# Eight-core filtered leaky ReLU: the copies of a and of p change engines between ScalarE and VectorE

## The chip, the cores and the metric

The kernel runs on the 8 cores of one Trainium2 chip. The cores share nothing but memory bandwidth; each has 64 of the 512 channels and both images of each channel, 128 images in all. The metric is the device time of one execution in microseconds, that is the time of the slowest core. Cores 0 to 3 are one die, cores 4 to 7 the other.

## The reference

```python
# layer 0: a Fourier feature per channel is added
fourier = sin(einsum('oc,chw->ohw', W, coord) + b)
x = x + fourier
# layer 1: FIR up by 2, leaky ReLU, FIR down by 2, each separable in rows and columns
out = x + bias
out = _sep_upfirdn(out, up_filter * 2, 2, 1, UP_PAD)       # 256x256 -> 512x512
out = leaky_relu(out, 0.2) * sqrt(2)
out = _sep_upfirdn(out, down_filter, 1, 2, DOWN_PAD)       # 512x512 -> 256x256
```

The input x is (2, 512, 256, 256) in fp32, and so is the output.

## The kernel before

Every FIR pass is a product with a banded matrix on TensorE. An image is called m, and takes this way:

- x_sum: GpSimd adds the image and its sine (f_sb, made by VectorE, once per channel, that is once for two images).
- a: TensorE filters up along one axis into a_ps, 128x1024 fp32 in two banks of PSUM (`up_rows_first`, `up_rows_second`). A copy (`copy_a`) brings a_ps to a_sb.
- y: TensorE filters up along the other axis, from a_sb into y_ps, four banks (`up_cols`). ScalarE writes the positive part to z (`relu`, two calls of 128x1024 per image), VectorE then adds the linear part from y_ps (`leaky`, two calls). Only `leaky` gives y_ps free (z_made).
- p: TensorE filters down along one axis, from z into p_ps, two tiles of one bank (128x512) each (`down_rows`). Two copies (`copy_p`) bring p_ps0 and p_ps1 to p_rows.
- o: TensorE filters down along the other axis, from p_rows into p_ps1 (`down_cols`). ScalarE copies it to o_out (`copy_o`), and SyncE stores it once per channel.

PSUM is full: two banks of a, four of y, two of p. There is one a_ps, so `up_rows_first` of the next image waits for `copy_a`.

The order on TensorE is written out by hand in `step(m)`: first half of a(m+1), all of y(m), second half of a(m+1), o(m-2), p(m-1). Steps 0, 1 and 126 stand outside a loop, and the loop runs 31 times over four steps. Within a step TensorE waits for a_copied (L406), z_made of either half (L423), p_copied (L458), and, between the first and the second half of p, for o_copied (L453), since p_ps1 still holds the o of the image before.

The queues of the other engines are in order, and are written out as well. Before the change ScalarE does, for each m, relu(m,0), relu(m,1), copy_o(m-2), copy_p(m-1,0), copy_p(m-1,1). VectorE does copy_a(m+1), leaky(m,0), leaky(m,1) and then half of a channel's f. Ahead of its loop VectorE makes the band matrices: up_band, then f of channel 0, then down_band, f of channel 1, and only then copy_a(0). SyncE starts an x load when a_ps of the image that used its buffer is made, a load of f_rows when f_sb is made, and a store when p_ps of a later image is made.

Of the kernel before, what the change touches and what calls it, by code (L numbers as in the profile page):

```python
# [9 lines left out]
def filtered_lrelu_kernel(nc, x, W, b, bias, up_filter, down_filter, out):  # L10
# [8 lines left out]
    IMAGES = BATCH * C  # L19
# [29 lines left out]
    with ctx:  # L49
        def sb(name, shape, dt=f32):  # L50
            return ctx.enter_context(nc.sbuf_tensor(name, shape, dt))

        def pb(name, shape):
            return ctx.enter_context(nc.psum_tensor(name, shape, f32))

        def sem(name):
            return ctx.enter_context(nc.semaphore(name))
# [31 lines left out]
        a_sb = [sb(f"a_sb{i}", [P, HT, UP]) for i in range(2)]  # L89
        z = [sb(f"z{i}", [P, UT, UP]) for i in range(2)]  # L90
        p_rows = [sb(f"p_rows{i}", [P, UT, H]) for i in range(2)]

        a_ps = pb("a_ps", [P, HT, UP])
        y_ps = pb("y_ps", [P, UT, UP])

        p_ps = [pb(f"p_ps{i}", [P, 2, H]) for i in range(2)]
# [21 lines left out]
        a_made = sem("a_made")  # L118
        a_copied = sem("a_copied")
        y_half = [sem(f"y_half{i}") for i in range(2)]  # L120
        y_made = sem("y_made")
        relu_made = sem("relu_made")
        z_made = [sem(f"z_made{i}") for i in range(2)]
        p_made = sem("p_made")
        p_copied = sem("p_copied")
        o_made = sem("o_made")
# [4 lines left out]
        def reached(eng, s, count):  # L131
            if count > 0:
                eng.wait_ge(s, count)
# [85 lines left out]
        @block.scalar  # L219
        def _(act):  # L220
            act.wait_ge(angle_ready, 1)
            nc.scalar.activation(trig[:, :], angle[:, :], ACT.Sin).then_inc(trig_ready, 1)  # L222
            act.wait_ge(angle_rows_ready, 1)
            nc.scalar.activation(trig_rows[:, :, :, :].rearrange("p q t c -> p (q t c)"),  # L224
                                 angle_rows[:, :, :, :].rearrange("p q t c -> p (q t c)"), ACT.Sin).then_inc(trig_rows_ready, 1)

            def relu(m, i):

                act.wait_ge(y_made, 2 * m + i + 1)
                reached(act, p_made, 2 * (m - 1))  # L230
                nc.scalar.activation(z[m % 2][:, 2 * i:2 * i + 2, :], y_ps[:, 2 * i:2 * i + 2, :], ACT.Relu,  # L231
                                     scale=GAIN * (1.0 - SLOPE)).then_inc(relu_made, 1)

            def copy_p(m, i):
                act.wait_ge(p_made, 2 * m + i + 1)
                reached(act, o_made, m - 1)
                nc.scalar.copy(p_rows[m % 2][:, 2 * i:2 * i + 2, :], p_ps[i][:, :, :]).then_inc(p_copied, 1)  # L237

            def copy_o(m):
                c, n = divmod(m, BATCH)  # L240

                act.wait_ge(o_made, m + 1)
                reached(act, o_stored[c % 2], 16 * (c // 2))
                nc.scalar.copy(o_out[c % 2][:, n, :, :], p_ps[1][:, :, :]).then_inc(  # L244
                    o_copied if m < IMAGES - 1 else last_o_copied, 1)

            for m in range(IMAGES):
                relu(m, 0)
                relu(m, 1)
                if m >= 2:  # L250
                    copy_o(m - 2)
                if m >= 1:
                    copy_p(m - 1, 0)
                    copy_p(m - 1, 1)
            copy_o(IMAGES - 2)
            copy_p(IMAGES - 1, 0)
            copy_p(IMAGES - 1, 1)
            copy_o(IMAGES - 1)

        @block.vector  # L260
        def _(dve):
# [65 lines left out]
            def f_first(c):  # L327
                dve.wait_ge(f_rows_loaded[c % 2], 16 * (c // 2) + 16)
                reached(dve, f_made, c)
                for t in range(HT):  # L330
                    last = nc.vector.tensor_scalar(f_part[:, t, :], f_rows[c % 2][:, 0, :], trig_rows[:, 0, t, c:c + 1],  # L331
                                                   bias_wide[:, c:c + 1], ALU.mult, ALU.add)
                last.then_inc(f_part_made, 1)

            def f_second(c):
                dve.wait_ge(f_part_made, c + 1)

                reached(dve, a_made, 2 * (c - 2) + 2)
                for t in range(HT):
                    last = nc.vector.scalar_tensor_tensor(f_sb[c % 2][:, t, :], f_rows[c % 2][:, 1, :],  # L340
                                                          trig_rows[:, 1, t, c:c + 1], f_part[:, t, :],
                                                          ALU.mult, ALU.add)
                last.then_inc(f_made, 1)

            def copy_a(m):

                dve.wait_ge(a_made, m + 1)
                reached(dve, y_made, 2 * (m - 1))
                nc.vector.tensor_copy(a_sb[m % 2][:, :, :], a_ps[:, :, :]).then_inc(a_copied, 1)  # L349

            def leaky(m, i):

                dve.wait_ge(relu_made, 2 * m + i + 1)
                banks = z[m % 2][:, 2 * i:2 * i + 2, :]
                nc.vector.scalar_tensor_tensor(banks, y_ps[:, 2 * i:2 * i + 2, :], GAIN * SLOPE, banks,  # L355
                                               ALU.mult, ALU.add).then_inc(z_made[i], 1)
# [5 lines left out]
            band_of_down()  # L362
            f_first(1)
            f_second(1)
            copy_a(0)
            for m in range(IMAGES):
                c, n = divmod(m, BATCH)
                if m + 1 < IMAGES:
                    copy_a(m + 1)
                leaky(m, 0)  # L370
                leaky(m, 1)
                if c + 2 < C:
                    if n == 0:
                        f_first(c + 2)
                    else:
                        f_second(c + 2)

        @block.tensor
        def _(pe):
# [118 lines left out]
def build_program(shapes):  # L498

    nc = bass.Bass("TRN2", target_bir_lowering=False)  # L500
    args = [nc.dram_tensor(f"in_{name}_dram", shape, mybir.dt.from_np(dtype), kind="ExternalInput").ap()
            for name, (shape, dtype) in shapes.items()]
    out = nc.dram_tensor("out_dram", shapes["x"][0], mybir.dt.float32, kind="ExternalOutput").ap()
    filtered_lrelu_kernel(nc, *args, out)
    return nc
# [20 lines left out]
```

## Time and profile before

| | |
|---|---|
| median of 3 runs | 841.4 us (839.39 to 841.44) |
| the profiled execution | 840.6 us |
| its span on the slowest core (core 2) | 839.1 us |
| spans of all cores | 833.4 to 839.1 us |
| TensorE busy | 794.9 us, 95% of the span |
| VectorE busy | 552.6 us, 66% |
| ScalarE busy | 475.1 us, 57% |
| GpSimd busy | 164.9 us, 20% |

TensorE's share is above nine tenths in every slice but the first two and the last, so the table is to be read as one saturated engine and three with room. In the chain that ended last TensorE has 93% of the span. The busy shares of VectorE and ScalarE don't say what a move between them costs; for that one reads in the order of time which of their instructions is done just before TensorE goes on.

### The profile page before, as it was taken

The numbers are of one execution on the slowest core, as the hardware profiler recorded it, in microseconds if no ns is written. First come the engines' busy times: TensorE is split into PE (matmuls) and PEld (weight loads), VectorE is DVE, ScalarE is ACT, GpSimd is POOL, SyncE is SP. The second block draws the span as 40 slices with busy tenths as digits, with TensorE's granted clock in tenths as the row PEclk, the third lists the DMA queues.
The fourth block names the chain that finished last, engine by engine and source line by source line (L and its number), as shares of the span: only waits on it lengthen the run. The fifth ranks groups of instructions, "written<-read, shape, count | busy, mean of one in ns | idle before, by whom it ended". The sixth has DMA issues, their size and how long they took to land.

```text
span 839.1 us, 42479 instructions; the slowest of 8 cores (833.4 to 839.1 us)
## 1 busy us (share of the span) xinstructions
PE 794.9 (95%) x18432; PEld 761.8 (91%) x18432; DVE 552.6 (66%) x683; ACT 475.1 (57%) x643; POOL 164.9 (20%) x139
## 2 busy tenths in 40 slices
PE   0398999999999999999999999999999999999997
PEld 0388999999999999999999999999999999999996
DVE  4564767667676766767667676676767667676662
ACT  1044556565665656656565665656556565565654
POOL 0212122112212212211221221222122122112210
PEclk9999999999999999999999999999999999999999
DMA  3233554554544544645644634544653653544602
GB/s 68 64 71 91 100 121 106 111 101 108 105 100 115 112 102 103 118 102 97 119 102 96 121 109 107 100 112 101 101 118 103 104 113 108 106 100 110 102 28 75
DMA packets 86059, 84.60 MB, mean 101 GB/s; under 512 B 3840, under 2 KB 86016, under 8 KB 86016
## 3 DMA queue, kind: packets, MB, share of 16 engines
q1 hardware_dynamic: 86016, 84.17, 46.9%
q14 instruction: 34, 0.28, 0.2%
q8 instruction: 9, 0.15, 0.1%
HBM read 50.48 MB, written 33.69 MB: 100 GB/s over the span
## 4 chain that ended last, share of the span: by engine, by line
PE 93%; DMA 2%; DVE 2%; ACT 1%; issue 1%; SPq 0%; DVEq 0%; ACTq 0%
PE p_ps L439 48%; PE y_ps L386 28%; PE a_ps L386 17%; DMA f_rows<-trig_dram 1%; ACT z L231 1%; DMA trig_dram<-trig 1%; DVE down_band L320 1%; DVE z L355 0%; ACT o_out L244 0%; DMA w_cols<-in_W_dram 0%; DVE f_part L331 0%; ACT L222 0%; ACT p_rows L237 0%; DVE a_sb L349 0%; DVE f_sb L340 0%
## 5 line engine op out<-in xcount | busy, mean ns | idle before, releaser
L231 ACT ACTIVATE z<-y_ps 128x1024 f32<-128x1024 f32 x256 | 248.2, 1021 | 216.2 <-PE y_ps L386 216.2
L349 DVE COPY a_sb<-a_ps 128x1024 f32<-128x1024 f32 x128 | 156.7, 1224 | 257.5 <-PE a_ps L386 257.5
L355 DVE SCALAR_TENSOR_TENSOR z<-y_ps,z 128x1024 f32<-128x1024 f32 x256 | 300.1, 1214 | 2.6 <-ACT z L231 2.6
L439 PE MATMUL p_ps<-down_band,z 128*64 128x67 f32 (+1 forms) x8192 | 287.2, 225 | 3.8 <-issue 3.1
L216 POOL TENSOR_TENSOR x_sum<-x_raw,f_sb 128x512 f32<-128x512 f32 x128 | 163.0, 1273 | 642.7 <-DVE f_sb L340 610.5
L439 PEld LDWEIGHTS p_ps<-down_band,z 128*64 128x64 f32 x8192 | 270.0, 137 | 10.2 <-issue 4.5
L386 PE MATMUL y_ps<-up_band,a_sb 64*128 64x133 f32 (+1 forms) x4096 | 262.3, 278 | 0.8 <-DVE z L355 0.8
L386 PEld LDWEIGHTS y_ps<-up_band,a_sb 64*128 64x128 f32 x4096 | 251.3, 189 | 1.7 <-issue 1.3
L237 ACT COPY p_rows<-p_ps 128x512 f32<-128x512 f32 x256 | 150.1, 586 | 117.3 <-PE p_ps L439 117.0
L386 PE MATMUL a_ps<-up_band,x_sum 64*128 64x138 f32 (+1 forms) x2048 | 176.6, 291 | 33.8 <-POOL x_sum L216 27.2
L386 PEld LDWEIGHTS a_ps<-up_band,x_sum 64*128 64x128 f32 x2048 | 140.7, 188 | 43.2 <-issue 34.5
L439 PE MATMUL p_ps<-down_band,p_rows 128*64 128x67 f32 (+1 forms) x4096 | 150.3, 226 | 1.8 <-ACT p_rows L237 1.8
L439 PEld LDWEIGHTS p_ps<-down_band,p_rows 128*64 128x64 f32 x4096 | 132.5, 137 | 17.9 <-issue 2.0
L244 ACT COPY o_out<-p_ps 128x512 f32<-128x512 f32 x128 | 75.1, 586 | 13.7 <-PE p_ps L439 3.7
L340 DVE SCALAR_TENSOR_TENSOR f_sb<-f_rows,trig_rows,f_part 128x256 f32<-128x256 f32 x128 | 55.7, 476 | 0.2
L331 DVE TENSOR_SCALAR f_part<-f_rows,trig_rows,bias_wide 128x256 f32<-128x256 f32 x128 | 46.5, 404 | 2.8 <-DMA f_rows<-trig_dram 2.8
L320 DVE SCALAR_TENSOR_TENSOR down_band<-down_ones,down_taps,down_band 128x72 f32<-128x72 f32 x11 | 5.0, 452 | 1.1
L222 ACT ACT_TABLE_LOAD x1 | 1.3, 1283 | 6.6 <-DVE angle L274 6.6
L305 DVE SCALAR_TENSOR_TENSOR up_band<-up_ones,up_taps,up_band 128x138 f32<-128x138 f32 x11 | 4.0, 362 | 1.6 <-DVE up_band L305 0.5
L224 ACT ACTIVATE trig_rows<-angle_rows 128x256 f32<-128x256 f32 x1 | 0.4, 416 | 6.8 <-DVE angle_rows L274 6.8
L288 DVE SCALAR_TENSOR_TENSOR phase_rows<-w_wide,coord_rows,b_wide 128x64 f32<-128x64 f32 x2 | 0.5, 282 | 5.4 <-DMA bias_wide<-in_bias_dram 5.4
L283 DVE TENSOR_SCALAR phase<-coord,w_cols,cols_offset 128x256 f32<-128x256 f32 x1 | 0.4, 411 | 1.8 <-DMA w_cols<-in_W_dram 1.8
(28 smaller groups left out, 7.8 us busy)
## 6 DMA issues: line engine op xcount, KB each, us to landing
x_raw<-in_x_dram SPq DMA_DIRECT2D x64, 512.0 KB, 5.6
out_dram<-o_out SPq DMA_DIRECT2D x64, 512.0 KB, 3.2
f_rows<-trig_dram SPq DMA_DIRECT2D x64, 256.0 KB, 7.8
trig_dram<-trig SPq DMA_DIRECT2D x1, 128.0 KB, 5.3
w_wide<-in_W_dram SPq DMA_DIRECT2D x1, 64.0 KB, 4.9
w_cols<-in_W_dram SPq DMA_DIRECT2D x2, 0.5 KB, 2.0
b_wide<-in_b_dram SPq DMA_DIRECT2D x1, 32.0 KB, 5.7
bias_wide<-in_bias_dram SPq DMA_DIRECT2D x1, 32.0 KB, 7.9
```

What stands on the lines that cost most here:

```text
L216: nc.gpsimd.tensor_tensor(x_sum[m % SUMS][:, :, :], x_raw[c % X_BUFFERS][:, n, :, :], f_sb[c % 2][:, :, :], ALU.add).then_inc(x_summed, 1)
L231: nc.scalar.activation(z[m % 2][:, 2 * i:2 * i + 2, :], y_ps[:, 2 * i:2 * i + 2, :], ACT.Relu, scale=GAIN * (1.0 - SLOPE)).then_inc(relu_m ...
L237: nc.scalar.copy(p_rows[m % 2][:, 2 * i:2 * i + 2, :], p_ps[i][:, :, :]).then_inc(p_copied, 1)
L244: nc.scalar.copy(o_out[c % 2][:, n, :, :], p_ps[1][:, :, :]).then_inc(o_copied if m < IMAGES - 1 else last_o_copied, 1)
L305: step = nc.vector.scalar_tensor_tensor(up_band[:, :], diagonal, up_taps[:, tap:tap + 1], up_band[:, :], ALU.mult, ALU.add)
L320: step = nc.vector.scalar_tensor_tensor(down_band[:, :], diagonal, down_taps[:, tap:tap + 1], down_band[:, :], ALU.mult, ALU.add)
L331: last = nc.vector.tensor_scalar(f_part[:, t, :], f_rows[c % 2][:, 0, :], trig_rows[:, 0, t, c:c + 1], bias_wide[:, c:c + 1], ALU.mult, AL ...
L340: last = nc.vector.scalar_tensor_tensor(f_sb[c % 2][:, t, :], f_rows[c % 2][:, 1, :], trig_rows[:, 1, t, c:c + 1], f_part[:, t, :], ALU.mu ...
L349: nc.vector.tensor_copy(a_sb[m % 2][:, :, :], a_ps[:, :, :]).then_inc(a_copied, 1)
L355: nc.vector.scalar_tensor_tensor(banks, y_ps[:, 2 * i:2 * i + 2, :], GAIN * SLOPE, banks, ALU.mult, ALU.add).then_inc(z_made[i], 1)
L386: return nc.tensor.matmul(bank[:, lo:hi], data[rows, g // 2, cols], up_band[rows, start:start + hi - lo], start=first, stop=True, skip_gro ...
L439: last = nc.tensor.matmul(bank[half * HALF:(half + 1) * HALF, j, lo:hi], data[:, k, col:col + HALF], down_band[:, start:start + hi - lo], ...
```

## The change

`copy_a` goes from VectorE to ScalarE, and the two `copy_p` go from ScalarE to VectorE. Shapes, buffers, semaphores and the whole order of TensorE stay. On ScalarE copy_a(0) stands ahead of the loop, and copy_a(m+1) behind relu(m,·) and copy_o(m-2). On VectorE the two copies of p(m-1) stand behind leaky(m,·) and ahead of the part of f.

```diff
-            def copy_p(m, i):
-                act.wait_ge(p_made, 2 * m + i + 1)
-                reached(act, o_made, m - 1)
-                nc.scalar.copy(p_rows[m % 2][:, 2 * i:2 * i + 2, :], p_ps[i][:, :, :]).then_inc(p_copied, 1)
+            def copy_a(m):
+
+                act.wait_ge(a_made, m + 1)
+                reached(act, y_made, 2 * (m - 1))
+                nc.scalar.copy(a_sb[m % 2][:, :, :], a_ps[:, :, :]).then_inc(a_copied, 1)
...
+            copy_a(0)
             for m in range(IMAGES):
                 relu(m, 0)
                 relu(m, 1)
                 if m >= 2:
                     copy_o(m - 2)
-                if m >= 1:
-                    copy_p(m - 1, 0)
-                    copy_p(m - 1, 1)
+                if m + 1 < IMAGES:
+                    copy_a(m + 1)
             copy_o(IMAGES - 2)
-            copy_p(IMAGES - 1, 0)
-            copy_p(IMAGES - 1, 1)
             copy_o(IMAGES - 1)
...
-            def copy_a(m):
-
-                dve.wait_ge(a_made, m + 1)
-                reached(dve, y_made, 2 * (m - 1))
-                nc.vector.tensor_copy(a_sb[m % 2][:, :, :], a_ps[:, :, :]).then_inc(a_copied, 1)
+            def copy_p(m, i):
+                dve.wait_ge(p_made, 2 * m + i + 1)
+                reached(dve, o_made, m - 1)
+                nc.vector.tensor_copy(p_rows[m % 2][:, 2 * i:2 * i + 2, :], p_ps[i][:, :, :]).then_inc(p_copied, 1)
...
-            copy_a(0)
             for m in range(IMAGES):
                 c, n = divmod(m, BATCH)
-                if m + 1 < IMAGES:
-                    copy_a(m + 1)
                 leaky(m, 0)
                 leaky(m, 1)
+                if m >= 1:
+                    copy_p(m - 1, 0)
+                    copy_p(m - 1, 1)
...
+            copy_p(IMAGES - 1, 0)
+            copy_p(IMAGES - 1, 1)
```

The start of ScalarE's queue, images 0 to 2, before (z0 and z1 are the two buffers of z, and so on; "waits" are the semaphores ahead of the row):

```order
L224 ACTIVATE trig_rows<-angle_rows 128x256 [waits angle_rows_ready]
L231 ACTIVATE z0<-y_ps 128x1024 [waits y_made] x2
L231 ACTIVATE z1<-y_ps 128x1024 [waits y_made] x2
L237 COPY p_rows0<-p_ps0 128x512 [waits p_made]
L237 COPY p_rows0<-p_ps1 128x512 [waits p_made]
L231 ACTIVATE z0<-y_ps 128x1024 [waits y_made,p_made] x2
L244 COPY o_out0<-p_ps1 128x512 [waits o_made]
L237 COPY p_rows1<-p_ps0 128x512 [waits p_made]
L237 COPY p_rows1<-p_ps1 128x512 [waits p_made]
```

and after:

```order
L224 ACTIVATE trig_rows<-angle_rows 128x256 [waits angle_rows_ready]
L238 COPY a_sb0<-a_ps 128x1024 [waits a_made]
L231 ACTIVATE z0<-y_ps 128x1024 [waits y_made] x2
L238 COPY a_sb1<-a_ps 128x1024 [waits a_made]
L231 ACTIVATE z1<-y_ps 128x1024 [waits y_made] x2
L238 COPY a_sb0<-a_ps 128x1024 [waits a_made,y_made]
L231 ACTIVATE z0<-y_ps 128x1024 [waits y_made,p_made] x2
L245 COPY o_out0<-p_ps1 128x512 [waits o_made]
L238 COPY a_sb1<-a_ps 128x1024 [waits a_made,y_made]
```

The first copy of a now follows the sines directly, each later one follows two relus and, from the third image on, a copy of o.

VectorE's queue from the last preparations on, before:

```order
L320 SCALAR_TENSOR_TENSOR down_band<-down_ones,down_taps,down_band 128x72 [waits setup_step] x11
L331 TENSOR_SCALAR f_part<-f_rows1,trig_rows,bias_wide 128x256 [waits f_rows_loaded1,f_made]
L331 TENSOR_SCALAR f_part<-f_rows1,trig_rows,bias_wide 128x256
L340 SCALAR_TENSOR_TENSOR f_sb1<-f_rows1,trig_rows,f_part 128x256 [waits f_part_made]
L340 SCALAR_TENSOR_TENSOR f_sb1<-f_rows1,trig_rows,f_part 128x256
L349 COPY a_sb0<-a_ps 128x1024 [waits a_made]
L349 COPY a_sb1<-a_ps 128x1024 [waits a_made]
L355 SCALAR_TENSOR_TENSOR z0<-y_ps,z0 128x1024 [waits relu_made] x2
```

and after, from the same f on:

```order
L339 SCALAR_TENSOR_TENSOR f_sb1<-f_rows1,trig_rows,f_part 128x256 [waits f_part_made]
L339 SCALAR_TENSOR_TENSOR f_sb1<-f_rows1,trig_rows,f_part 128x256
L353 SCALAR_TENSOR_TENSOR z0<-y_ps,z0 128x1024 [waits relu_made] x2
L330 TENSOR_SCALAR f_part<-f_rows0,trig_rows,bias_wide 128x256 [waits f_rows_loaded0,f_made]
L330 TENSOR_SCALAR f_part<-f_rows0,trig_rows,bias_wide 128x256
L353 SCALAR_TENSOR_TENSOR z1<-y_ps,z1 128x1024 [waits relu_made] x2
L347 COPY p_rows0<-p_ps0 128x512 [waits p_made]
L347 COPY p_rows0<-p_ps1 128x512 [waits p_made]
```

No copy of a is left on VectorE: leaky follows f directly, and the copies of p follow leaky.

## Rows read from the trace of the kernel before

**Rows 1.** Cores, two of eight: span and mean granted TensorE clock.

```profile
core 2: 839.1 us, clock 0.995
core 6: 833.4 us, clock 1.000
```

**Rows 2.** Waits of core 2: waiter, releaser, total us, times, longest.

```profile
PE a_ps L386 <- POOL x_sum L216: 27.2, 1, 27.2
...
PE a_ps L386 <- DVE a_sb L349: 6.4, 2, 4.9
```

**Rows 3.** Half of the loop: stretch, length, busy us by engine, granted clock.

```profile
413.00:820.00 407.00, 406.52 (x9526) 390.18 (x9526) 275.87 (x326) 244.68 (x331) 83.52 (x66) 1.00 0.49 103
```

**Rows 4.** Timeline of the first steps: start, us, engine, line; idle before, releaser.

```profile
25.91 6.01 DVE L320 SCALAR_TENSOR_TENSOR down_band<-down_ones,down_taps,down_band 128x72 f32<-128x72 f32 x11
...
28.61 1.28 PE L386 MATMUL a_ps<-up_band,x_sum 64*128 64x133 f32 x8
...
33.76 1.26 POOL L216 TENSOR_TENSOR x_sum<-x_raw,f_sb 128x512 f32<-128x512 f32 x1 [5.49 <-DVE f_sb L340]
...
34.83 1.28 PE L386 MATMUL a_ps<-up_band,x_sum 64*128 64x133 f32 x8 [4.94 <-DVE a_sb L349]
...
38.91 1.94 ACT L231 ACTIVATE z<-y_ps 128x1024 f32<-128x1024 f32 x2 [23.37 <-PE y_ps L386]
...
40.01 1.22 DVE L349 COPY a_sb<-a_ps 128x1024 f32<-128x1024 f32 x1 [5.32 <-PE a_ps L386]
...
41.38 0.73 PE L386 MATMUL a_ps<-up_band,x_sum 64*128 64x133 f32 x8 [1.48 <-DVE a_sb L349]
...
42.51 3.85 PE L386 MATMUL y_ps<-up_band,a_sb 64*128 64x133 f32 x32 [0.40 <-DVE z L355]
...
45.91 1.94 ACT L231 ACTIVATE z<-y_ps 128x1024 f32<-128x1024 f32 x2 [5.06 <-PE y_ps L386]
...
48.81 0.73 PE L386 MATMUL a_ps<-up_band,x_sum 64*128 64x133 f32 x8
...
50.63 1.66 PE L386 MATMUL y_ps<-up_band,a_sb 64*128 64x133 f32 x24 [0.40 <-DVE z L355]
```

**Rows 5.** Groups of ScalarE: count, busy us, mean ns of one, idle before.

```profile
L231 ACT ACTIVATE z<-y_ps 128x1024 f32<-128x1024 f32 x256 | 248.2, 1021 | 216.2 <-PE y_ps L386 216.2
...
L237 ACT COPY p_rows<-p_ps 128x512 f32<-128x512 f32 x256 | 150.1, 586 | 117.3 <-PE p_ps L439 117.0
```

**Rows 6.** Timeline of one step in the loop.

```profile
405.29 2.01 PE L386 MATMUL y_ps<-up_band,a_sb 64*128 64x133 f32 x32
...
407.95 1.22 DVE L349 COPY a_sb<-a_ps 128x1024 f32<-128x1024 f32 x1 [2.02 <-PE a_ps L386]
...
408.70 2.23 PE L439 MATMUL p_ps<-down_band,z 128*64 128x67 f32 x64
409.03 0.58 ACT L244 COPY o_out<-p_ps 128x512 f32<-128x512 f32 x1
409.10 2.35 DVE L355 SCALAR_TENSOR_TENSOR z<-y_ps,z 128x1024 f32<-128x1024 f32 x2
...
410.86 0.73 PE L386 MATMUL a_ps<-up_band,x_sum 64*128 64x133 f32 x8
```

**Rows 7.** Timeline of the last images, behind the loop.

```profile
822.99 2.38 PE L386 MATMUL y_ps<-up_band,a_sb 64*128 64x133 f32 x32
...
826.19 2.35 DVE L355 SCALAR_TENSOR_TENSOR z<-y_ps,z 128x1024 f32<-128x1024 f32 x2 [2.62 <-ACT z L231]
...
829.67 1.18 PE L439 MATMUL p_ps<-down_band,p_rows 128*64 128x67 f32 x32 [0.88 <-ACT p_rows L237]
```

**Rows 8.** Stretch of 4 us on core 2, then core 6; third number from the end: clock.

```profile
42.00:46.00 4.00, 3.60 (x32) 3.38 (x32) 2.14 (x4) 0.09 (x1) 0.00 (x0) 0.57 0.66 140
...
42.00:46.00 4.00, 3.59 (x66) 3.31 (x68) 2.21 (x4) 1.56 (x2) 0.00 (x0) 1.00 0.52 75
```

**Rows 9.** Timeline: TensorE idle in the first pass of the loop, nothing to wait for.

```profile
76.08 2.61 PE L439 MATMUL p_ps<-down_band,z 128*64 128x70 f32 x49 [2.37 <-issue]
```

## The prediction

> **What bounds the kernel now.** I read the cores first. The spans run from 833.4 us (core 6) to 839.1 us (core 2) [rows 1], and the metric is the last of them. Then the busy times of a long stretch of the loop: between 413 and 820 us TensorE is busy 406.52 of 407.00 us at the full clock, VectorE 275.87 and ScalarE 244.68 [rows 3]. Nothing that only moves vector work can make this stretch shorter by more than half a microsecond; it can make it longer if TensorE comes to wait. So the gain, if there is one, lies ahead of the loop and behind it, and the loss, if there is one, lies in the loop, 125 times over. The list of waits says where TensorE waits at all: once 27.2 us for the first x_sum, which the change does not touch, and twice, 6.4 us together, for the copy of a [rows 2]. The timeline shows both of these, 4.94 and 1.48 us, in the first two steps, with two waits of 0.40 us for leaky close behind [rows 4]. These four places and the last images are what I work out.
>
> **A constant that is used throughout.** The copy of a that starts at 40.01 ends at 41.23 and TensorE's first product behind it starts at 41.38 [rows 4]: 0.15 us from the end of a copy to the first product. I take the same for a copy by ScalarE, and 0.15 us from the last product to a copy.
>
> **The price of copy_a on ScalarE.** The trace has no such copy. ScalarE's relu, of the same shape and also from PSUM to SBUF, takes 1021 ns, its copy of half the shape 586 ns [rows 5]. Lower bound 1.02 us, upper bound twice 586 ns, 1.17 us; I take 1.02, since the relu has the very shape, and a copy does no more per element. Two relus on end take 1.94 us [rows 4], 0.10 less than twice 1.021, so an instruction of ScalarE that has nothing to wait for starts 0.10 us before the one ahead ends. The Trainium skill (VectorE: DVE Perf Modes, The TRN2 errata) gives ScalarE 172 cycles plus one per element from PSUM, an estimate of 1.00 us here, and the half copy of the trace, 586 ns against 570 by that rule, agrees within 3%.
>
> **The price of copy_p on VectorE.** VectorE's copy of twice the size took 1.22 us [rows 6]. Half of it, 0.61, is the lower bound; with a fixed part it is more. ScalarE's two sizes differ by 0.435 us for 512 elements and so have a fixed part of 0.15; the same fixed part here gives 0.69. I take 0.70 and 0.80 as the upper bound, 0.11 more than ScalarE's.
>
> **Part 1, copy_a(0).** Its input is complete at 28.61 + 1.28 = 29.89 us [rows 4]. VectorE is then in the 6.01 us of the down band, followed by f of channel 1, and gets to it only in time for TensorE to go on at 34.83 [rows 4]. ScalarE has nothing to do from the sines to the first relu at 38.91 after an idle time of 23.37 us [rows 4]. There the copy runs from 30.04 to 31.06, TensorE goes on at 31.21: **3.62 us less**. What is late next? The x_sum of image 1 is there, as it comes from the same f as image 0. That of image 2 is made from 33.76 to 35.02 [rows 4] and is wanted at 41.38 - 3.62 = 37.76. leaky(0,0) needs VectorE from 38.91 - 3.62 + 1.02 = 36.3 on, and VectorE is through with f by the time x_sum of image 2 starts, 33.76. So nothing takes the place of this wait.
>
> **Part 2, copy_a(1).** In the times of before: a(1) is complete at 39.9, VectorE copied at once, and TensorE went on at 41.38 [rows 4]. ScalarE has its two relus until 38.91 + 1.94 = 40.85, copies from 40.75 to 41.77, and TensorE goes on at 41.92: **0.55 us more** (0.55 to 0.80 by the bounds).
>
> **Part 3, leaky no longer behind copy_a.** leaky(0,0) can start at 39.95 and not at 41.2. Its wait of 0.40 us at 42.51 goes, and so does that of leaky(1,1) at 50.63 [rows 4]: **0.80 us less**. In step 1 copy_a(2) follows relus that end at 45.91 + 1.94 = 47.85, ends at 48.77 and lets TensorE go at 48.92, where it went on at 48.81 [rows 4]: **0.11 us more** (up to 0.36).
>
> Sum of the first steps: -3.62 + 0.55 - 0.80 + 0.11 = **-3.76 us**.
>
> **Part 4, the loop.** In a step of the loop TensorE wants the copied a_ps at 410.86. Before, copy_a runs from 407.95 to 409.17, a cover of 1.5 us. Now it stands behind copy_o on ScalarE, which runs from 409.03 to 409.61 and has to wait for the products of o [rows 6]. The copy then goes from 409.51 to 410.53, TensorE could go on at 410.68, and wants to at 410.86: 0.18 us of cover are left. That is thin, but the start and the end of it hang on the same TensorE, step after step, so it does not drift. Cost in the loop: **0**. copy_o itself, for which the second half of p waits, stands where it stood. VectorE now does leaky(m,0) at 408.1 and leaky(m,1) until 410.5 (before: until 409.10 + 2.35 = 411.45 [rows 6]), then the copies of p, 410.5 to 411.9, the second of them released by the products that end at 410.93. p_rows is wanted by the o products of the next step, which come about 1 us ahead of 408.70 and again a step later; a step is 6.15 us (9526 products in 407 us [rows 3], 144 in a step), so at about 413.8, a cover of 1.9 us. f, behind the copies, comes some 0.5 us later and has a step to spare. The SyncE queue sees only f_made move by that, and its loads are made a step and more ahead.
>
> **Part 5, the last images.** up_cols(127) takes 2.38 us at 822.99 where the same 32 products take 2.01 in the loop [rows 6], as it waits for leaky(126,1) [rows 7]. That goes: 0.37 less. But p(126) is then copied by VectorE, whose last two leaky end at 826.19 + 2.35 = 828.54 [rows 7], less 0.37: 828.17. Its copies then run to 829.5, TensorE starts the o products at 829.65 and not at 829.67 [rows 7]. The last copy of p costs 0.11 more. Sum: **+0.1 us** (-0.2 to +0.4).
>
> **The sum** is -3.76 + 0 + 0.1, about -3.6 us. The profiled execution took 840.6 us (span 839.1 and 1.5 around it); it lies 0.8 below the median of the three runs, 841.4. 840.6 - 3.6 = **837.0 us**. A measurement of this kernel can tell about 0.3%, 2.5 us, from no change, so the gain is visible but not by much.
>
> **Rival A: TensorE comes to wait in the loop; slower.** One mechanism: copy_a(m+1) ends too late behind copy_o. It decides from an end of the copy at 410.71, which is 410.86 less 0.15. If ScalarE starts it only when copy_o has ended, at 409.61, and it takes 1.17, it ends at 410.78, and each step loses 0.07 us: 125 x 0.07 = 8.8, less the 3.6, so 845.8 us. With the 1.22 us that VectorE took for the shape [rows 6] it is 0.12 per step, 852 us. For it: the cover is the thinnest number of this text. Against it: all four of relu, copy, overlap and release have rows, and each would have to be at its bad end. Chance 0.08.
>
> **Rival B: the gain at the start is eaten; no change.** The start has costs that differ from core to core. On core 2 the granted clock is 0.57 from 42 to 46 us, mostly the lower level of 1.2 GHz, and 32 products stand there where core 6, at 1.00, that is 2.4 GHz, did 66 [rows 8]; what core 2's TensorE had just before were the waits of 1.48 and 0.40 us. The 32 products of y took 3.85 us there [rows 4] and 2.01 in the loop [rows 6]: such a fall costs 1.8. The new wait of part 2 is 1.48 + 0.55 = 2.03 us in one piece, so cores that escaped, as core 6, may now fall. Besides, the first pass of the loop has idle times without a cause in the profile, 2.37 us at one place on core 2 [rows 9], and these may come out longer when TensorE is there earlier. One of both on the slowest core gives 837.0 + 1.8 to 837.0 + 3, 839 to 840 us; both with the spread of the runs, 841.4. Chance 0.19.
>
> **Rival C: more than the sum; faster still.** The first products keep the pace of the lower level: 8 of them take 1.28 us at 28.61 and again at 34.83, and 0.73 at 41.38 [rows 4]. With the idle time ahead of 34.83 cut from 4.94 to 1.3 us TensorE is nearly without a break from 27 us on, and the clock may rise within step 0 instead of at its end: y(0) lies between 34.83 + 1.28 = 36.1 and 39.3 (the second half of a(1), 0.6 us, ends at 39.9), 3.2 us at least, and would take the 2.01 of the loop [rows 6]. That is 1.2 to 1.5 less, 835.5 us. The Trainium skill (TensorE: Matmul & The Clock Gate, The HAM clock gate) says that activity releases the throttle and that the point varies from run to run with the phase in which the first product falls; by that rule the rise is a draw, and it may come with the earlier start or not. Chance 0.10.
>
> **Chances.** The sum as worked out 0.63, rival A 0.08, rival B 0.19, rival C 0.10. Of the first, one tenth or so falls inside the 2.5 us through the spread of the runs, 839.39 to 841.44. Faster by over 0.3% (below 838.9): 0.57 + 0.04 of B + 0.10 = 0.71. Within 0.3%: 0.06 + 0.14 of B = 0.20. Slower by over 0.3%: 0.08, and 0.01 of B, 0.09. The range leaves out A and the ends of B and C: 834.5 to 841.0.
>
> **What would show it.** Part 1: TensorE's wait of 4.94 us is about 1.3, the first relus start near 35.3. Part 2: its second wait is about 2.0 and is put down to ScalarE's copy. Part 3: no wait of TensorE for leaky in the first three steps. Part 4: TensorE busy all but 0.5 us of 407 in the loop, copy_a at 1.02 us, starting 0.5 us after copy_o starts. Part 5: the last wait for p_rows about 1.0 us, and put down to VectorE. The prediction is wrong if ScalarE's copy takes more than about 1.2 us, if TensorE's busy share in the loop falls, or if the clock falls on more cores than before.

## The result and the profile after

| | before | after |
|---|---|---|
| median of 7 runs each, taken in turn | 839.39 us (838.66 to 841.44) | 836.86 us (833.59 to 840.68) |
| ratio | | 0.9961, 95% interval 0.9942 to 0.9980 |
| span of the slowest core in the profiled execution | 839.1 us (core 2) | 832.1 us (core 6) |
| spans of all cores | 833.4 to 839.1 us | 823.9 to 832.1 us |

The kernel became 0.4% faster. By the ratio that is about 3.3 us, and the interval reaches from 1.7 to 4.9 us; the two medians in the table differ by 2.5 us, which lies inside it. The two spans differ by 7.0 us, more than that. They are two executions on other cores: TensorE's first product stands at 27.19 us on core 2 of before and at 23.66 us on core 6 of after, 3.5 us apart, and this wait for the first x_sum has nothing to do with the change. So I count from the first product.

The timeline of the changed kernel, core 6, first steps (columns as in [rows 4]):

```profile
22.38 6.03 DVE L319 SCALAR_TENSOR_TENSOR down_band<-down_ones,down_taps,down_band 128x72 f32<-128x72 f32 x11
...
23.66 2.71 PE L386 MATMUL a_ps<-up_band,x_sum 64*128 64x133 f32 x16 [23.66 <-POOL x_sum L216]
...
26.46 1.01 ACT L238 COPY a_sb<-a_ps 128x1024 f32<-128x1024 f32 x1 [11.72 <-PE a_ps L386]
...
27.62 1.27 PE L386 MATMUL a_ps<-up_band,x_sum 64*128 64x133 f32 x8 [1.25 <-ACT a_sb L238]
...
31.48 1.94 ACT L231 ACTIVATE z<-y_ps 128x1024 f32<-128x1024 f32 x2 [4.01 <-PE y_ps L386]
...
33.31 1.02 ACT L238 COPY a_sb<-a_ps 128x1024 f32<-128x1024 f32 x1
...
34.47 1.27 PE L386 MATMUL a_ps<-up_band,x_sum 64*128 64x133 f32 x8 [2.16 <-ACT a_sb L238]
...
35.51 3.18 PE L386 MATMUL y_ps<-up_band,a_sb 64*128 64x133 f32 x32
...
39.08 2.13 PE L439 MATMUL p_ps<-down_band,z 128*64 128x67 f32 x64
...
41.31 0.73 PE L386 MATMUL a_ps<-up_band,x_sum 64*128 64x133 f32 x8
...
44.07 0.66 PE L386 MATMUL a_ps<-up_band,x_sum 64*128 64x133 f32 x8
```

ScalarE now copies the first a while VectorE is still in the down band. TensorE's idle time ahead of the second a is 1.25 us, where it was 4.94 [rows 4]. The next one, 1.48 before, is 2.16 and ScalarE's, because its copy starts only when two relus are through. The two waits of 0.40 us for leaky are gone. From the first product to the start of step 2 it was 48.81 - 27.19 = 21.62 us on core 2 of before; now it is 41.31 - 23.66 = 17.65 us: 3.97 us less. From there to the end of the span the two traces differ little, 839.1 - 48.81 = 790.3 us before and 832.1 - 41.31 = 790.8 after.

The waits of TensorE on core 6 after:

```profile
PE p_ps L439 <- issue: 5.3, 3, 2.4
PE a_ps L386 <- ACT a_sb L238: 3.4, 2, 2.2
PE p_ps L439 <- DVE p_rows L347: 2.1, 2, 1.1
...
PE p_ps L439 <- ACT o_out L245: 1.1, 5, 0.2
```

The 6.4 us for the copy of a [rows 2] have become 3.4. A step of the loop, same core, same columns:

```profile
406.83 1.17 PE L439 MATMUL p_ps<-down_band,p_rows 128*64 128x67 f32 x32
...
407.84 2.23 PE L439 MATMUL p_ps<-down_band,z 128*64 128x67 f32 x64
408.17 0.59 ACT L245 COPY o_out<-p_ps 128x512 f32<-128x512 f32 x1
408.65 1.02 ACT L238 COPY a_sb<-a_ps 128x1024 f32<-128x1024 f32 x1
409.55 1.39 DVE L347 COPY p_rows<-p_ps 128x512 f32<-128x512 f32 x2
410.00 0.73 PE L386 MATMUL a_ps<-up_band,x_sum 64*128 64x133 f32 x8
```

The same part of a step before is in [rows 6]. copy_a ends at 409.67, TensorE goes on at 410.00; with the 0.15 us from a copy to a product, 0.18 us of cover are left. The stretch of the loop, beside [rows 3] (length, then busy us of TensorE, its weight loads, VectorE, ScalarE and GpSimd, then the clock):

```profile
413.00:820.00 407.00, 406.38 (x9554) 390.25 (x9553) 286.97 (x392) 228.92 (x267) 81.62 (x64) 1.00 0.51 101
```

TensorE is as busy as before, and a step, from one first half of a to the next, takes 6.14 us in both. VectorE has 11 us more to do, ScalarE 16 less. The prices of the two copies, from the groups of after:

```profile
L347 DVE COPY p_rows<-p_ps 128x512 f32<-128x512 f32 x256 | 174.9, 686 | 13.1 <-PE p_ps L439 10.4
...
L238 ACT COPY a_sb<-a_ps 128x1024 f32<-128x1024 f32 x128 | 130.4, 1019 | 11.7 <-PE a_ps L386 11.7
```

And the last images, to be read beside [rows 7]:

```profile
815.63 2.12 PE L386 MATMUL y_ps<-up_band,a_sb 64*128 64x133 f32 x32
...
820.85 1.28 DVE L347 COPY p_rows<-p_ps 128x512 f32<-128x512 f32 x2
...
822.27 1.18 PE L439 MATMUL p_ps<-down_band,p_rows 128*64 128x67 f32 x32 [1.08 <-DVE p_rows L347]
```

y takes 2.12 us where it took 2.38, since it no longer waits for leaky; the products of o wait 1.08 us for VectorE's copy where they waited 0.88 for ScalarE's. From the start of y to these products it was 829.67 - 822.99 = 6.68 us and is 822.27 - 815.63 = 6.64. The products of o of the last image wait 1.01 us for their p_rows, 0.88 before.

### The profile page after: what moved, and what is told of

It is laid out like the page before. It is cut to its first block, busy times and chain, and to the rows that moved or that the text cites. A ratio compares the mean times of both kernels' runs of the same rounds, so it can differ in the third digit from the quotient of the medians.

```text
span 832.1 us, 42479 instructions; the slowest of 8 cores (823.9 to 832.1 us)
## 1 busy us (share of the span) xinstructions
PE 791.9 (95%) x18432; PEld 759.5 (91%) x18432; DVE 572.6 (69%) x811; ACT 442.7 (53%) x515; POOL 165.1 (20%) x139
## 4 chain that ended last, share of the span: by engine, by line
PE 93%; ACT 2%; issue 2%; DMA 2%; DVE 1%; POOL 0%; SPq 0%; ACTq 0%; DVEq 0%; POOLq 0%
PE p_ps L439 47%; PE y_ps L386 28%; PE a_ps L386 17%; ACT z L231 1%; DMA f_rows<-trig_dram 1%; DMA trig_dram<-trig 1%; ACT o_out L245 0%; DMA w_cols<-in_W_dram 0%; ACT a_sb L238 0%; DVE p_rows L347 0%; ACT L222 0%; POOL x_sum L216 0%; DVE z L353 0%; DVE f_part L330 0%; DVE f_sb L339 0%
## 5 line engine op out<-in xcount | busy, mean ns | idle before, releaser
L347 DVE COPY p_rows<-p_ps 128x512 f32<-128x512 f32 x256 | 174.9, 686 | 13.1 <-PE p_ps L439 10.4
L238 ACT COPY a_sb<-a_ps 128x1024 f32<-128x1024 f32 x128 | 130.4, 1019 | 11.7 <-PE a_ps L386 11.7
```

The source lines that it names most:

```text
L238: nc.scalar.copy(a_sb[m % 2][:, :, :], a_ps[:, :, :]).then_inc(a_copied, 1)
L347: nc.vector.tensor_copy(p_rows[m % 2][:, 2 * i:2 * i + 2, :], p_ps[i][:, :, :]).then_inc(p_copied, 1)
```

## The experiments

**The first copy alone.** Only copy_a(0) goes to ScalarE.

```diff
--- before
+            act.wait_ge(a_made, 1)
+            nc.scalar.copy(a_sb[0][:, :, :], a_ps[:, :, :]).then_inc(a_copied, 1)
             for m in range(IMAGES):
                 relu(m, 0)
...
             f_second(1)
-            copy_a(0)
```

> The kernel of before, but copy_a(0) alone is done by ScalarE, ahead of its loop; all other copies stay where they were before the change. Theory (the gain is the first copy of a, which stood behind the down band and f of channel 1 on VectorE): TensorE's idle time of 4.94 us becomes 1.25, its next waits of 1.48 and 0.40 us stay, the loop and the end stay, and the time falls by 3.6 us of 839.4, ratio about 0.9957. Rival (the gain comes from leaky, which no longer stands behind copy_a on VectorE): ratio 0.999 to 1.000, as leaky still stands behind it here.

Measured: 836.44 us against 839.96, ratio 0.9954, interval 0.9936 to 0.9972: 2.4 to 5.4 us less. TensorE on its core 3, timeline:

```profile
25.00 2.70 PE L387 MATMUL a_ps<-up_band,x_sum 64*128 64x133 f32 x16 [25.00 <-POOL x_sum L216]
...
28.95 1.27 PE L387 MATMUL a_ps<-up_band,x_sum 64*128 64x133 f32 x8 [1.25 <-ACT a_sb L248]
...
35.45 0.73 PE L387 MATMUL a_ps<-up_band,x_sum 64*128 64x133 f32 x8 [1.48 <-DVE a_sb L351]
...
36.58 3.83 PE L387 MATMUL y_ps<-up_band,a_sb 64*128 64x133 f32 x32 [0.40 <-DVE z L357]
...
42.86 0.73 PE L387 MATMUL a_ps<-up_band,x_sum 64*128 64x133 f32 x8
```

One moved instruction brings 1.25 in place of 4.94, with the waits of 1.48 and 0.40 untouched. From the first product to step 2 it is 42.86 - 25.00 = 17.86 us, 3.76 less than before. By the times this alone brings as much as the whole change; whether the rest brings anything is asked next.

**All but the first copy.** copy_a(0) stays on VectorE, the rest is as changed.

```diff
--- after
-            copy_a(0)
             for m in range(IMAGES):
                 relu(m, 0)
...
             f_second(1)
+            dve.wait_ge(a_made, 1)
+            nc.vector.tensor_copy(a_sb[0][:, :, :], a_ps[:, :, :]).then_inc(a_copied, 1)
             for m in range(IMAGES):
```

> The changed kernel, but copy_a(0) is done by VectorE at its old place behind f of channel 1; all later copies of a are ScalarE's and all copies of p VectorE's. Theory: the rest of the change sums to +0.55 (copy_a(1) behind two relus), -0.80 (leaky earlier), +0.11 (copy_a(2)) and +0.10 (the end), that is 0.0 us; ratio 0.999 to 1.001, TensorE's idle time of 4.94 us is back, then one of about 2.0. Rival (leaky carries the gain): the time falls by 2 us or more, ratio under 0.998.

Measured: 837.60 us against 839.96, ratio 0.9983, interval 0.9966 to 1.0000: 1.4 us less, and the interval holds both nothing and 2.9 us. The timeline of its core 2 is sharper:

```profile
25.69 1.28 PE L387 MATMUL a_ps<-up_band,x_sum 64*128 64x133 f32 x8 [25.69 <-POOL x_sum L216]
...
33.33 1.28 PE L387 MATMUL a_ps<-up_band,x_sum 64*128 64x133 f32 x8 [4.94 <-DVE a_sb L363]
...
40.23 1.28 PE L387 MATMUL a_ps<-up_band,x_sum 64*128 64x133 f32 x8 [2.16 <-ACT a_sb L238]
...
47.10 0.73 PE L387 MATMUL a_ps<-up_band,x_sum 64*128 64x133 f32 x8
```

47.10 - 25.69 = 21.41 us, 0.21 less than before; the wait of 4.94 is back. On these four cores the two parts add up: 3.76 + 0.21 = 3.97, what the whole change brought to this point. All four had the same kind of start, with one fall of the clock in it, but they are one core of each run, and step 2 is not the end of it: the second wait for leaky lies behind its start. The first copy of o comes in step 2, behind all waits of the first steps. Its start, counted from TensorE's first product, in the traces of all eight cores:

| | median of 8 cores | lowest and highest |
|---|---|---|
| before | 26.83 us | 25.07 and 27.60 |
| first copy alone | 23.64 us | 21.53 and 24.39 |
| all but the first copy | 25.24 us | 24.16 and 25.70 |
| the whole change | 21.97 us | 20.47 and 22.27 |

Here the first copy brings 3.2 us and the rest 1.6 us, together 4.8 of the 4.9 of the whole change. So copy_a(0) is the larger part of the gain, about two thirds, but not all of it; the 1.6 us agree with the 1.4 us of this run's time. How much the clock has in single differences is not shown, since it fell at the start on six cores of before, of after and of the first run, and on four of this one.

**How much cover copy_a has.** copy_a on ScalarE in four and in eight pieces, to make it longer.

```diff
--- after
-                nc.scalar.copy(a_sb[m % 2][:, :, :], a_ps[:, :, :]).then_inc(a_copied, 1)
+                for t in range(HT):
+                    for first in range(0, UP, 256):        # 128 for eight pieces
+                        last = nc.scalar.copy(a_sb[m % 2][:, t, first:first + 256], a_ps[:, t, first:first + 256])
+                last.then_inc(a_copied, 1)
```

> The changed kernel, copy_a as four copies of 128x256 on ScalarE instead of one of 128x1024. A piece should take 0.15 + 0.21 = 0.36 us and start 0.10 before the one ahead ends: 1.15 us in all, 0.13 later than one copy. Theory (0.18 us of cover stand in the loop behind copy_a): no loss in the loop, TensorE busy in all but 0.6 us of 407, time within 1 us of the changed kernel. Rival (the cover is thinner, and the measured gain is short of the sum because TensorE already waits a little): at least 0.05 us per step, 6 us and more over the changed kernel.

> The changed kernel, copy_a as eight copies of 128x128 on ScalarE. A piece should take 0.15 + 0.11 = 0.26 us: 8 x 0.26 - 7 x 0.10 = 1.38 us, 0.36 later than one copy. Theory (cover of 0.18 us): each step of the loop loses 0.18 us, 125 x 0.18 = 22 us, and TensorE waits for a_sb in every step. If the wait for o_copied and not the one for a_copied sets the loop whatever copy_a takes, nothing is lost.

Measured: four pieces 835.31 us, eight pieces 865.35 us, one run each beside a before of 839.96, so that their times tell a loss only from several us on; the steps in the traces are sharper. The timeline of the loop, four pieces on core 7:

```profile
405.35 0.73 PE L389 MATMUL a_ps<-up_band,x_sum 64*128 64x133 f32 x8
...
410.13 1.21 ACT L240 COPY a_sb<-a_ps 128x256 f32<-128x256 f32 x4
...
411.49 0.73 PE L389 MATMUL a_ps<-up_band,x_sum 64*128 64x133 f32 x8
```

and eight pieces on core 2:

```profile
405.96 0.73 PE L389 MATMUL a_ps<-up_band,x_sum 64*128 64x133 f32 x8 [0.18 <-ACT a_sb L240]
...
410.74 1.46 ACT L240 COPY a_sb<-a_ps 128x128 f32<-128x128 f32 x8
...
412.35 0.39 PE L389 MATMUL a_ps<-up_band,x_sum 64*128 64x133 f32 x2 [0.18 <-ACT a_sb L240]
```

A copy of 1.21 us, 0.19 longer, costs nothing: the step is 6.14 us, and the copy ends at 411.34, just 0.15 ahead of the product. A copy of 1.46 us, 0.44 longer, stretches the step to 412.35 - 405.96 = 6.39 us, 0.25 more. So the cover is 0.44 - 0.25 = 0.19 us, where the prediction had 0.18. What goes beyond it is paid in every step: 125 x 0.25 = 31 us, and the one run is 28 us above the changed kernel. Rival A's mechanism exists, with the deciding point that was given for it; the change stays on the near side. The expected 22 us for eight pieces were short because the pieces took 1.46 us in all, not 1.38.

**The other order on ScalarE.**

```diff
--- after
+                if m + 1 < IMAGES:
+                    copy_a(m + 1)
                 if m >= 2:
                     copy_o(m - 2)
-                if m + 1 < IMAGES:
-                    copy_a(m + 1)
```

> The changed kernel with one change of order on ScalarE: copy_a(m+1) ahead of copy_o(m-2) instead of behind it. Theory (TensorE is held in every step by copy_o, which ends at 409.61 and lets the second half of p go at 409.76): copy_a then runs from 408.85 to 409.87, copy_o from 409.77 to 410.35, the second half of p starts at 410.50, 0.74 us later: 125 x 0.74 = 92 us more, about 929 us. Rival (copy_o has slack, and the thing to keep early is copy_a): under 10 us more.

Measured: 925.2 us, one run. TensorE's waits on core 3:

```profile
PE p_ps L439 <- ACT o_out L245: 81.7, 125, 0.7
```

That is a wait in every step for copy_o, 92 us expected and 88 found (925.2 - 836.9). Of the two, copy_o must come first, at the price of the cover of copy_a.

**The two waits of copy_o.** The run above says that TensorE is held by copy_o if it comes late. In the step of the changed kernel shown above the products of o end at 406.83 + 1.17 = 408.00 and the copy of o starts at 408.17. Two semaphores are read in a row between them, o_made first, then o_stored, which was reached long ago.

```diff
--- after
                 c, n = divmod(m, BATCH)
-                act.wait_ge(o_made, m + 1)
                 reached(act, o_stored[c % 2], 16 * (c // 2))
+                act.wait_ge(o_made, m + 1)
```

> The changed kernel; copy_o takes its two waits in the other order, o_stored (long reached) first and o_made last. Theory: copy_o starts 0.16 us after the last product of o, and one of two semaphore reads in a row, 0.055 us, is taken off a path on which TensorE stands in every step; a step of the loop falls from 6.137 to about 6.08 us, the time by 6 to 7 us below the changed kernel, ratio to before about 0.988 to 0.989. Rival (the step is TensorE's own work, and the start of the second half of p is not held): no change against the changed kernel, ratio 0.996.

Measured: 827.35 us (826.12 to 828.47) against 839.47, ratio 0.9857, interval 0.9834 to 0.9880. The timeline of core 1, two steps:

```profile
404.59 2.18 PE L439 MATMUL p_ps<-down_band,z 128*64 128x67 f32 x64
...
406.70 0.73 PE L386 MATMUL a_ps<-up_band,x_sum 64*128 64x133 f32 x8
...
410.68 2.18 PE L439 MATMUL p_ps<-down_band,z 128*64 128x67 f32 x64
...
412.79 0.39 PE L386 MATMUL a_ps<-up_band,x_sum 64*128 64x133 f32 x2
```

The 64 products of p take 2.18 us where they took 2.23 [rows 6], and 2.13 where no copy of o stands between their halves (39.08 in the first steps above). The step is 6.09 us where it was 6.14; the median of all steps in the traces goes from 6.137 to 6.083. That is 0.054 us in each of 125 steps, 6.8 us; the ratios give 8.7 us, with some 2.5 us of noise either way. And yet the view that the prediction trusted shows next to nothing of it:

```profile
413.00:820.00 407.00, 404.38 (x9598) 390.96 (x9598) 285.55 (x394) 226.81 (x264) 81.53 (x64) 1.00 0.56 102
```

TensorE's busy time goes from 406.38 to 404.38 us, though 44 more products stand in the same stretch. A product's record lasts some 220 ns, and one starts about every 30 ns, so a pause of 0.1 us between two of them lies wholly under the record of the first. The starts show it: between the two halves of p, where TensorE waits for copy_o, the next product starts 0.156 us behind the last one in the loops of before and after (medians), and 0.102 us behind it here.

**The same for all waits of this kind.**

```diff
--- the kernel of the run before
-                act.wait_ge(y_made, 2 * m + i + 1)
                 reached(act, p_made, 2 * (m - 1))
+                act.wait_ge(y_made, 2 * m + i + 1)
...
-                dve.wait_ge(p_made, 2 * m + i + 1)
                 reached(dve, o_made, m - 1)
+                dve.wait_ge(p_made, 2 * m + i + 1)
```

> As the run before (o_made last), and the same order for relu (p_made first, y_made last) and the copies of p (o_made first, p_made last). Theory: relu and the copies of p are not what TensorE waits for in the loop, so the loop stays as in the run before; behind the loop two relus, two copies of p and copy_o stand on the path, so 0.1 to 0.3 us less. If relu(m,1) is what now holds copy_o, a step gets up to 0.03 us shorter, 4 us in all.

Measured: 827.46 us, ratio 0.9872, interval 0.9837 to 0.9907: the same as the run before, and so is the median step, 6.083 us. relu and the copies of p are covered in the loop; the 0.1 to 0.3 us expected behind it are too small for the times to show.

**The two waits in the kernel of before.** The diff of copy_o from above, applied to the kernel of before.

> The kernel of before with only the two waits of copy_o in the other order. Theory: this step saving does not hang on who copies a and p; a step falls by 0.055 us here too, 6 to 7 us less than before, ratio about 0.992. Rival (it needs the change, as leaky or copy_a on VectorE is the next thing late): less than 2 us.

Measured: 833.68 us against 839.47, ratio 0.9932, interval 0.9910 to 0.9955: 5.8 us. The median step falls to 6.082 us here, as much as in the changed kernel, so the saving in the loop does not hang on the change. The times don't show it as sharply: 0.9932 x 0.9961 = 0.9893 lies just outside the interval of both together, 0.9857 (0.9834 to 0.9880), though the product itself is uncertain by about 0.003.

**A third wait, already reached.**

```diff
--- after
                 act.wait_ge(o_made, m + 1)
                 reached(act, o_stored[c % 2], 16 * (c // 2))
+                reached(act, y_made, 2 * m)
```

> The changed kernel with a third wait in copy_o, behind the two it has: y_made of the same image, reached long before. Theory (each further semaphore read behind o_made costs 0.055 us on the path by which TensorE gets to the second half of p): the step of the loop goes from 6.137 to 6.19 us, the time by 6 to 7 us up from the changed kernel, to about 843. Rival (the gain of the other order came from o_stored itself, not from the number of reads behind o_made): step and time as in the changed kernel.

Measured: 843.44 us against 839.62, ratio 1.0044, interval 1.0011 to 1.0078. The timeline of its core 7:

```profile
405.52 1.17 PE L440 MATMUL p_ps<-down_band,p_rows 128*64 128x67 f32 x32
...
408.74 0.73 PE L387 MATMUL a_ps<-up_band,x_sum 64*128 64x133 f32 x8
...
411.71 1.18 PE L440 MATMUL p_ps<-down_band,p_rows 128*64 128x67 f32 x32
```

From one set of products of o to the next it is 411.71 - 405.52 = 6.19 us, against 6.14 with one semaphore read behind o_made and 6.09 with none. A semaphore of another kind, y_made, costs as much as o_stored did: it is the number of reads behind o_made that costs, 0.05 us each, not o_stored itself.

## Why the prediction was right, and where it was not

The forecast was 837.0 us, measured were 836.86. The absolute agreement owes something to luck: the forecast started from the 840.6 us of one execution, and the kernel of before came out at 839.39 in the same runs as the change. The difference is what counts: -3.6 us predicted, -3.3 measured (-1.7 to -4.9). The mechanism was right in its main part, the first copy of a, and in the loop. The gain through leaky was sized too small, which the times are too coarse to show and the traces do show.

- **The constant** of 0.15 us: 26.46 + 1.01 = 27.47 to 27.62 by ScalarE, 0.15. Right.
- **The prices**: copy_a 1.02 predicted, 1.019 measured; copy_p 0.70 predicted, 0.686 measured. VectorE's fixed part, 2 x 0.686 - 1.22 = 0.15 us, is ScalarE's.
- **Part 1**, -3.62: 7.64 us from the first product to the second a before (34.83 - 27.19), 3.96 after (27.62 - 23.66), -3.68. The run with the first copy alone shows that this is the larger part of the gain.
- **Part 2**, +0.55 with a bound of 0.80: the wait went from 1.48 to 2.16, +0.68. The size was off by 0.13. The copy follows the relus, so what counts is how soon the second half of a starts behind the first relu. That is 39.27 - 38.91 = 0.36 us on core 2 of before and 31.67 - 31.48 = 0.19 on core 6 of after, where y(0) took 3.19 us and not 3.57. The same 2.16 came out in the second experiment.
- **Part 3**, -0.80 + 0.11: no wait for leaky is left, and the copy of a(2) lets TensorE go at 41.31, 0.10 after the 39.08 + 2.13 at which the products of p end in that trace. The direction was right, the size was not. The prediction took each wait for leaky at the 0.40 us of idle time that the profile lists, but the last records cover part of a wait, as in the loop. From the first to the second half of a, step 2 of before took 52.09 - 48.81 = 3.28 us on core 2, and 3.28 to 3.30 on all eight, where a step of the loop takes 2.41: 0.87 lost, for one listed 0.40. The two products on either side of that wait start 0.67 us apart, where 0.07 is usual there, and the rest is in shorter pauses that no list of waits has.

```profile
52.09 0.66 PE L386 MATMUL a_ps<-up_band,x_sum 64*128 64x133 f32 x8
```

  After, it is 44.07 - 41.31 = 2.76 us on core 6 and 2.38 to 2.48 on the other seven. Where the clock did not fall, step 1 shows it too: 3.72 us on core 3 of before and 2.38 on core 3 of after. With parts 1 and 2 the prediction had 3.76 us less for the first steps; up to the first copy of o it was 4.9 us less, by the medians of eight cores. The times show 3.3 us, and 4.9 is the end of their interval.
- **Part 4**, 0 in the loop: right, and its cover of 0.18 us was measured as 0.19 by making the copy longer.
- **Part 5**, +0.1 us for the end: 6.64 against 6.68 up to the products of o of image 126, and 1.01 us of wait instead of 0.88 at the last ones: -0.04 + 0.13 = +0.1. Right in the sum, with two misses that cancel: y was to take 0.37 us less and took 2.38 - 2.12 = 0.26 less, while the two copies of p in a row took 1.28 us for the 1.33 reckoned and began before the last leaky had ended.
- **Rival A** did not happen, and the runs with longer copies show why.
- **Rival B**: its mechanism was not seen to grow. TensorE's idle times without a cause, all in the first pass of the loop, add up to 5.3 us on core 6 after, and to 3.1 us on core 2 before, but they differ as much between the cores of one execution: 0.6 to 5.6 us before, 0.3 to 5.3 after. The waits of core 6 of before:

```profile
PE p_ps L439 <- issue: 0.6, 3, 0.3
```

  and of core 4 of after:

```profile
PE p_ps L439 <- issue: 0.3, 1, 0.3
```

  What sets them stays open; no run here was made on it. They are as large as the whole gain, and the metric takes the slowest core, so they can well be a large part of the spread of the times; that is argued, not shown. The fall of the clock at the start came on six of eight cores before and on six after. Three cores of before, core 2 among them, fell a second time in the first pass of the loop, and none of after did; whether the change has a part in that is not shown. Core 6 kept the upper level from 42 to 46 us before [rows 8]; after the change, with a wait of 2.16 us ahead, it fell like most (stretch of 4 us on core 6 after, columns as in [rows 8]):

```profile
34.00:38.00 4.00, 3.53 (x32) 3.56 (x34) 1.61 (x3) 0.33 (x1) 0.00 (x0) 0.57 0.81 162
```

- **Rival C** did not happen: on core 6 the first eight products of step 0 still took 1.27 us and y(0) 3.19, against 2.01 in the loop. On all eight cores the second half of a(1) starts 7.9 to 8.6 us behind TensorE's first product; with 2.01 us for y(0) it would be about 6.8.

**One step of the argument was false.** The prediction said that nothing which only moves vector work could shorten the loop by more than half a microsecond, as TensorE was busy for 406.52 of 407.00 us. Another order of two waits on ScalarE shortened each step by 0.054 us, 66 steps or 3.6 us in this stretch and 6.8 us in all. It did not touch the forecast of the loop, because the change leaves copy_o where it was, but the reasoning "busy, so not waiting" does not hold for short waits. The size of part 3 comes of the same trust in listed times. The Trainium skill (Perfetto Trace Analysis, Identifying the Most-Contended Engine) warns that the busy share of products is not a good measure of how close a kernel is to its limit, and names the share of peak FLOPs and the busy share of weight loads instead. The warning holds here; the busy time of weight loads went from 390.25 to 390.96 us of 407, so it barely moved either.

## What to carry to other kernels

When two engines share copies, look at the start and the end of the kernel first: a single copy queued behind set-up work was worth about two thirds here of what the whole swap of 384 copies brought. In a loop, ask for each moved copy what stands ahead of it on its new engine and how much time is left until the saturated engine wants it, and measure that cover by making the copy longer. Put the wait that comes last as the last one ahead of an instruction on the critical path, also where TensorE looks fully busy. And size a wait by the starts of successive steps, not by the idle time listed for it. The changed kernel with that order, 827.35 us, is the fastest here, 1.4% below before.

## What was not expected of the hardware

A semaphore that was reached long ago still costs ScalarE about 0.055 us when it is read behind the one that releases the instruction: steps of 6.09, 6.14 and 6.19 us with none, one and two such reads. A pause of about 0.1 us of TensorE in each of 125 steps shows in no idle time of its records. And of two copies of 128x512 in a row on VectorE the second starts 0.09 us before the first ends (two of 686 ns in 1.28 us), much as on ScalarE (two of 1.02 us in 1.94).
